# Cross-attention: value product every second step, two banks for the keys, and GpSimd started by VectorE's sums

**Trace summary.** One profiled execution on the slowest core, in us unless ns is written; L12 is line 12 of the kernel. 1 busy time (PEld: TensorE's weight loads), 2 busy tenths in 40 slices (PEclk: granted clock), 3 DMA queues, 4 the chain that ended last, 5 costly groups with the idle time before them and its releaser, 6 DMA issues. The chain is left out here.

```text
span 1699.0 us, 44072 instructions
## 1 busy us (share of the span) xinstructions
PE 1529.6 (90%) x18002; PEld 1291.3 (76%) x18002; DVE 1405.3 (83%) x2505; ACT 1123.5 (66%) x2187; POOL 743.4 (44%) x725
## 2 busy tenths in 40 slices
PE   4989899998639999999999999999999999999456
PEld 4777777776517888888888888888888888888224
DVE  3788888887475889989889889899898898898587
ACT  1666666665336777777777777777777777776474
POOL 0465655565163344444434434534444444343014
PEclk9999999999778999999999999999999999999677
DMA  8000000000032111111111111111111111110001
GB/s 221 1 1 1 1 1 1 2 1 1 26 123 62 40 48 50 51 50 51 43 46 50 50 50 51 41 48 50 50 50 50 39 49 50 51 50 2 1 12 33
DMA packets 43289, 67.91 MB, mean 40 GB/s; under 512 B 9365, under 2 KB 41810, under 8 KB 42962
## 3 DMA queue, kind: packets, MB, share of 16 engines
q1 hardware_dynamic: 43090, 65.11, 13.3%
HBM read 63.26 MB, written 1.84 MB: 38 GB/s over the span
## 5 line engine op out<-in xcount | busy, mean ns | idle before, releaser
L1115 POOL TENSOR_TENSOR xa_CW<-xa_CTX,xa_CH 128x500 fp32r<-128x500 f32 x187 | 306.8, 1641 | 591.5 <-ACT xa_CH L1309 591.5
L1337 DVE TENSOR_TENSOR xl_ACC<-xl_ACC,xl_PB 125x896 f32<-125x896 f32 x320 | 439.1, 1372 | 11.0
L1301 ACT ACTIVATE xl_PB<-banks,xl_BIB,xl_SCB 125x896 f32<-125x896 f32 x384 | 401.3, 1096 | 31.5 <-PE banks L1173 31.5
L1328 DVE TENSOR_SCALAR xl_PB<-xl_PB 125x896 f32<-125x896 f32 x384 | 248.8, 648 | 64.6 <-ACT xl_PB L1301 63.5
L1283 ACT ACTIVATE xl_V<-banks 125x256 f32<-125x256 f32 x384 | 147.9, 385 | 154.8 <-PE banks L1140 154.8
L1140 PE MATMUL banks<-xa_WVhigh,xa_CH 128*125 128x256 f32 x768 | 238.5, 311 | 0.0
L1140 PE MATMUL banks<-xa_WVlow,xa_CH 128*125 128x256 f32 x768 | 215.8, 281 | 0.0
L1140 PE MATMUL banks<-xa_WVhigh,xa_CW 128*125 128x256 f32 x768 | 215.7, 281 | 0.0
L1274 ACT ACTIVATE xl_KXhigh<-banks,xa_bk 128x500 fp32r<-128x500 f32 x192 | 130.5, 680 | 100.1 <-PE banks L1140 100.1
L1189 PE MATMUL banks<-xl_PB,xl_V 125*32 125x112 f32 x6144 | 187.2, 262 | 1.5 <-DVE xl_PB L1328 1.5
L1344 DVE SCALAR_TENSOR_TENSOR xl_KXlow<-banks,xa_bk,xl_KXhigh 128x500 fp32r<-128x500 f32 x192 | 137.4, 716 | 54.9 <-ACT xl_KXhigh L1274 54.1
(11 more groups left out here) (223 smaller groups left out, 3772.9 us busy)
## 6 DMA issues: line engine op xcount, KB each, us to landing
xa_CTX<-in_ctxT SPq DMA_DIRECT2D x93, 500.0 KB, 3.6
fw_QUT<-in_W_quT SPq DMA_DIRECT2D x1, 2048.0 KB, 13.0
fw_WO<-in_W_o SPq DMA_DIRECT2D x1, 2048.0 KB, 18.9
xq_WR<-in_w_gating SPq DMA_DIRECT2D x1, 2048.0 KB, 9.4
X<-in_x SPq DMA_DIRECT2D x1, 1792.0 KB, 9.6
out<-ff_R SPq DMA_DIRECT2D x16, 112.0 KB, 1.9
xa_CTX<-in_ctxT SPq DMA_DIRECT2D x1, 1500.0 KB, 14.8
xq_WL<-in_w_linear SPq DMA_DIRECT2D x1, 1024.0 KB, 11.7
```

Source lines behind the costliest of these rows:

```text
L1115: nc.gpsimd.tensor_tensor(context_piece(CW, i), context_piece(CTX, i), context_piece(CH, i), ALU.subtract).then_inc(ctx_low, 1)
L1301: nc.scalar.activation(PB[t % PR][:, :, :], banks[0:TK, 2 * i:2 * i + KT, 0:QW], ACT.Exp, scale=SCB[j][:, t:t + 1], bias=BIB[j][:, t:t + 1 ...
L1328: nc.vector.tensor_scalar(pt, pt, E_HI, E_LO, ALU.min, ALU.max).then_inc(clipped, 1)
L1337: nc.vector.tensor_tensor(ACC[j][:, :, :], prev[:, :, :], PB[t % PR][:, :, :], ALU.add).then_inc(summed, 1)
```

**Timings so far.**

| | before |
|---|---|
| time, median of 3 runs | 1701.81 us (1698.41 to 1705.91) |
| the profiled execution: its time, its span | 1701.85 us, 1699.0 us |
| busy of the span: TensorE, VectorE, ScalarE, GpSimd | 90%, 83%, 66%, 44% |
| 800 to 1500 us from the start (the loop): TensorE, VectorE, ScalarE, GpSimd busy in each 100 us | 100, 88 to 91, 73 to 74, 44 |
| granted clock of TensorE in that stretch | 1.00 |
| ACC sums on VectorE (320 of one form), mean | 1372 ns, 439.1 us in all |
| CW on GpSimd (187 of one form), mean | 1641 ns, 306.8 us in all |

**Computes.**

```python
k = proj(at, Wk, bk, T); v = proj(at, Wv, bv, T)       # at: context, T = 1500, 16 heads of 16
scores = jnp.einsum('bhsd,bhtd->bhst', q, k) / scale
scores = jnp.clip(scores, -50.0, 50.0)
scores = jnp.where(attend, scores, -10000.0)
scores = jnp.clip(scores, -50.0, 50.0)
probs = jax.nn.softmax(scores, axis=-1)
probs = probs / (probs.sum(axis=-1, keepdims=True) + 1e-08)
ctx = jnp.einsum('bhst,bhtd->bhsd', probs, v)
delta = rs * (ctx @ Wo.T + bo)
delta = (delta - mu) / jnp.sqrt(var + EPS_LN) * ln_gamma + ln_beta
```

**Modification.** The value product of two steps is done at once, in every even step but the first (64 matmuls in place of 32 in every step); for this there are six buffers of V and PB in place of four. The two V tiles of a step share one bank and leave it in one ScalarE copy. The keys alternate between two banks, one of which takes the projection too, now at the end of step 3. ScalarE takes over the first half of reading output and denominators, VectorE reads the second half in one operation, later in the step, and one small copy for each pair is dropped. On GpSimd the context's low part waits for the step's second sum on VectorE, and the spreading of queries goes to u = 3 and u = 4, each behind the step's first sum; the mask columns go to u = 4, and the addition to X comes ahead of the low part of its step (s = 10).

```diff
-PR = 4
+PR = 6
...
-    V_BANK, O_BANK, K_BANK = (4, 5), 6, 7
+    V_BANK, O_BANK, K_BANK = 4, 6, (5, 7)
+    D_BANK = K_BANK[1]
-    PROJECT, NORM, ADD_DELTA = 3, {4: (0, 1), 5: (2,), 6: (3,), 10: (4, 5), 11: (6,)}, (6, 8, 9)
+    PROJECT, NORM, ADD_DELTA = 3, {5: (0, 1), 6: (2,), 7: (3,), 11: (4, 5)}, (7, 8, 10)
+    SPREAD = (3, 4)
...
# GpSimd, in pair(g, first, last)
+                        if u in SPREAD and not (last and j == 1):
+                            pool.wait_ge(summed, b * AC + 2 * u)
+                            spread_queries(ng, nj, b + 1, (SPREAD.index(u),))
+                        if s in ADD_DELTA and not first:
+                            if s not in (j * STEPS + w for w in SPREAD):
+                                pool.wait_ge(summed, b * AC + 2 * u)
+                            add_delta(g - 1, ADD_DELTA.index(s))
+                        if u == SPREAD[1] and not (last and j == 1):
+                            if not (first and j == 0):
+                                pool.wait_ge(exp_done, b * TILES)
+                            mask_columns(ng, nj, b + 1)
                         if more(last, s, C_AHEAD):
                             i = (s + C_AHEAD) % STEPS
                             pool.wait_ge(ctx_high, g * 2 * STEPS + s + 1)
+                            pool.wait_ge(summed, b * AC + 2 * u + 1)
                             nc.gpsimd.tensor_tensor(context_piece(CW, i), context_piece(CTX, i), context_piece(CH, i), ALU.subtract).then_inc(ctx_low, 1)
-                        if not (last and j == 1):
-                            if u == 1:
-                                if not (first and j == 0):
-                                    pool.wait_ge(s_done, b * TILES)
-                                spread_queries(ng, nj, b + 1)
-                            if u == 2:
-                                if not (first and j == 0):
-                                    pool.wait_ge(exp_done, b * TILES)
-                                mask_columns(ng, nj, b + 1)
-                        if s in ADD_DELTA and not first:
-                            add_delta(g - 1, ADD_DELTA.index(s))
...
# TensorE
                 def values_product(n, u):
-                    pe.wait_ge(v_ready, n * 2 + 2)
-                    for i in range(2):
+                    pe.wait_ge(v_ready, n + 1)
+                    for i in range(-2, 2):
                         t = 2 * u + i
                         pe.wait_ge(clipped, n * 2 + i + 1)
...
                             pu = (u - 1) % STEPS
-                            if pu == 0 and not (first and j == 0):
-                                pe.wait_ge(d_read, b)
-                            values_product(n - 1, pu)
+                            if pu == 1 and not (first and j == 0):
+                                pe.wait_ge(o_read, b)
+                            if pu % 2 == 1:
+                                values_product(n - 1, pu)
...
-                            values(n + 1, (u + 1) % STEPS, (0,))
-                        if s == PROJECT and not first:
-                            pe.wait_ge(k_ready, n + K_AHEAD)
-                            project(g - 1)
-                        if more(last, s, 1):
-                            values(n + 1, (u + 1) % STEPS, (1,))
+                            values(n + 1, (u + 1) % STEPS)
                         if more(last, s, K_AHEAD):
-                            pe.wait_ge(k_ready, n + K_AHEAD)
-                            if s == PROJECT and not first:
+                            pe.wait_ge(k_ready, n + K_AHEAD - 1)
+                            if s == PROJECT + 1 and not first:
                                 pe.wait_ge(delta_ready, g)
                             i = (s + K_AHEAD) % STEPS
                             if i % KT == 0:
                                 pe.wait_ge(ctx_low, n + K_AHEAD + KT - C_AHEAD)
                             keys(n + K_AHEAD, i)
+                        if s == PROJECT and not first:
+                            pe.wait_ge(k_ready, n + K_AHEAD)
+                            project(g - 1)
...
# ScalarE
+                def first_heads(b):
+                    act.wait_ge(pv_done, (b * STEPS + STEPS) // 2)
+                    act.wait_ge(den_done, b + 1)
+                    if b:
+                        act.wait_ge(o_read, b)
+                    nc.scalar.activation(OM[:, :, :], output_by_head()[:, :, 0, :], ACT.Copy, scale=D2[:, 0:1]).then_inc(o_half, 1)
...
-                    for i in range(2):
-                        act.wait_ge(v_done, n * 2 + i + 1)
-                        nc.scalar.activation(V[(2 * u + i) % PR][:, :], bank[V_BANK[i]][0:TK, 0:H], ACT.Copy).then_inc(v_ready, 1)
+                    act.wait_ge(v_done, n + 1)
+                    t = 2 * u % PR
+                    nc.scalar.activation(V[:, t:t + 2, :], bank[V_BANK][0:TK, 0:2 * H].rearrange("t (i h) -> t i h", i=2), ACT.Copy).then_inc(v_ready, 1)
```

More of the change, by code:

```diff
@@ L1007, in cross_loop @@
         KX = [sb(f"KX{part}", [P, KT, CL], F32R) for part in ("high", "low")]
-        V = [sb(f"V{i}", [TK, H]) for i in range(PR)]
+        V = sb("V", [TK, PR, H])
         PB = [sb(f"PB{i}", [TK, KT, QW]) for i in range(PR)]
@@ L1015, in cross_loop @@
         ONES = sb("ONES", [TK, 32])
[L1016 to L1019, removed]
+        OM = sb("OM", [P, 2 * KT, S])
+        ODR = sb("ODR", [P, 2 * KT, S])
+        OR, DR = ODR[:, 0:KT, :], ODR[:, KT:2 * KT, :]
         DE = sb("DE", [P, KT, S])
@@ L1026, in cross_loop @@
         DS, DMV, DV, DLN, DR_ = (sb(f"dn_{n}", [T, w]) for n, w in (("stats", 6), ("mv", 2), ("var", 1), ("log", 1), ("rstd", 1)))
-        NS, NMV = sb("n3_stats", [T, 6]), sb("n3_mv", [T, 2])
+        NS = sb("n3_stats", [T, 6])
         dn_stats, dn_aggregated, dn_var, dn_log, dn_rstd = (sem(f"dn_{n}") for n in ("stats", "aggregated", "var", "log", "rstd"))
         dn_ready, affine, x_added = sem("dn_ready"), sem("affine"), sem("x_added")
-        n3_stats, n3_aggregated, n3_kept = sem("n3_stats"), sem("n3_aggregated"), sem("n3_kept")
+        n3_stats, n3_aggregated = sem("n3_stats"), sem("n3_aggregated")
         ctx_in, ctx_high, ctx_low = [sem(f"ctx_in{c}") for c in range(CHUNKS)], sem("ctx_high"), sem("ctx_low")
@@ L1034, in cross_loop @@
         s_done, exp_done, clipped, summed = sem("s_done"), sem("exp_done"), sem("clipped"), sem("summed")
-        pv_done, den_done, o_half, o_read, d_half, d_read, post = (
-            sem(s) for s in ("pv_done", "den_done", "o_half", "o_read", "d_half", "d_read", "post"))
+        pv_done, den_done, o_half, o_read, post = (sem(s) for s in ("pv_done", "den_done", "o_half", "o_read", "post"))
         cn_ready, delta_done, delta_ready = sem("cn_ready"), sem("delta_done"), sem("delta_ready")
         qb_ready, mb_ready, ones_ready = sem("qb_ready"), sem("mb_ready"), sem("ones_ready")
-        DELTA_STEPS = 7
+        DELTA_STEPS = 6
         QB_STEPS = 2
@@ L1048, in pairs, with output_by_head @@
                 body(g, g == 0, g == PAIRS - 1)
+        def output_by_head():
+            return bank[O_BANK][:, 0:2 * KT * PAIR_COLS].rearrange("p (k h s) -> p k h s", k=2 * KT, h=2)
         def half_rows(half):
@@ L1089, in add_delta, with spread_queries @@
                         nc.gpsimd.tensor_tensor(xg, xg, DL[:, :].unsqueeze(1), ALU.add).then_inc(x_added, 1)
-                def spread_queries(g, j, b):
-                    for part in range(2):
+                def spread_queries(g, j, b, parts=(0, 1)):
+                    for part in parts:
                         q = QT[part][:, :, bass.ds(g * T + j * S, S)]
@@ L1097, in spread_queries @@
                             D4[:, :].unsqueeze(1).unsqueeze(3).to_broadcast([P, KT, 4, S]), ALU.mult).then_inc(qb_ready, 1)
-                    pool.wait_ge(qb_ready, b * QB_STEPS + QB_STEPS)
+                        pool.wait_ge(qb_ready, b * QB_STEPS + part + 1)
                 def mask_columns(g, j, b):
@@ L1148, in keys, with values @@
                     c, m = i // KT, i % KT
-                    split_products(bank[K_BANK][:, 0:CK], lambda a, kt: WK[a][:, kt, m * P:(m + 1) * P],
+                    split_products(bank[K_BANK[p % 2]][:, 0:CK], lambda a, kt: WK[a][:, kt, m * P:(m + 1) * P],
                                    lambda a, kt: ctx_parts[a][:, kt, c * CK:(c + 1) * CK]).then_inc(k_done, 1)
-                def values(n, u, tiles, early=False):
-                    for i in tiles:
+                def values(n, u):
+                    if n:
+                        pe.wait_ge(v_ready, n)
+                    for i in range(2):
                         t = 2 * u + i
[L1156 to L1159, removed]
+                        mm = split_products(bank[V_BANK][0:TK, i * H:(i + 1) * H], lambda a, kt: ctx_parts[a][:, kt, t * TK:(t + 1) * TK],
+                                            lambda a, kt: WV[a][:, kt, :])
+                    mm.then_inc(v_done, 1)
```

(71 more changed lines are left out.)

**Estimate beforehand.** The prediction took TensorE to set the loop's pace, with VectorE at 88 to 91% following without holding it up on average. 16 + 3 - 9 gave some 10 us less: 1691 us, 8 times in 10 between 1678 and 1704 us.

**After the run.** Change in run time: -0.37%.

| | before | after |
|---|---|---|
| time, median | 1703.81 us (6 runs, 1698.41 to 1705.99) | 1696.41 us (6 runs, 1691.46 to 1697.68) |
| ratio, 95% interval | | 0.9963 (0.9948 to 0.9978) |
| the profiled execution: its time, its span | 1701.85 us, 1699.0 us | 1696.35 us, 1694.6 us |
| the loop, first to last load for the scores | 1053.95 us (521.64 to 1575.59) | 1051.35 us (521.28 to 1572.63) |
| a pair in the middle of the loop | 66.46 us | 66.40 us |

A forecast was written before the change was run, and what follows sets the result against it.

The forecast's parts named there:

- 16 us of switches saved on TensorE: TensorE's value product: taking 64 matmuls at once saves a 0.17 us weight switch in 96 of 192 steps, 16 us.
- 3 us at the projection: Keys on TensorE no longer queue behind the projection's read: another 2 to 4 us saved, entered as 3.
- 9 us given back by a wait on GpSimd: Step 11's keys on TensorE wait about 0.6 us for GpSimd's low part in each of 15 pairs, costing 9 us.
- likeliest case: Whole kernel: faster by over 0.5%, chance 0.56; within 0.5% had 0.34, slower 0.10.
- scores followed by V at no extra cost: TensorE's steps without a product: scores followed by V were taken to cost no more than scores followed by the product.
- The three terms: Weight switches on TensorE 16 us saved, projection 3 us saved, GpSimd wait 9 us lost: some 10 us less.
- The step of the sum that failed: Step 10: VectorE's first sum ends 2.49 us after the product's start, so GpSimd's low part comes at 8.1 us.
- at least 5.6 us forecast: GpSimd in step 10: query spreading, addition to X, mask copies (1.33 + 1.59 + 1.06 us), plus low part, 1.64 us.
- What was thought not to count: VectorE and ScalarE: shorter output reading and sums no longer meeting GpSimd's work should hardly count; no size given.

**Why the prediction was partly right, and where it failed.**

The prediction was 1691 us, 10 us below the time before, from 16 us of switches saved on TensorE, 3 us at the projection, and 9 us given back by a wait on GpSimd. Measured were 1696.41 against 1703.81 us, inside its range of 1678 to 1704. That it came so near is partly luck: the loop, the only place where gains were forecast, is just 2.6 us shorter in the profiled executions. Its likeliest case, faster by over 0.5%, did not come: the ratio is 0.9963, with an interval of 0.9948 to 0.9978.

**Main cause of the outcome.** The gain on TensorE came nearly as forecast and was mostly given back by one wait in 14 of the 16 pairs of sequences (a pair takes twelve steps, 0 to 11): in step 11 TensorE waits for the context's low part, which GpSimd begins only behind its query spreading, addition to X and mask copies of step 10. Steps 10 and 11 took 11.69 us in place of 10.78, while the other ten steps of a pair gained 1.0 us, so a pair went from 66.46 to 66.40 us. Moving the addition to X alone one step earlier cut the wait from 0.88 to 0.19 us and the time to 1685.83 us (ratio to before 0.9899, 0.9878 to 0.9920).

**The switch of weights.** The prediction had 0.17 us saved in 96 steps, and scores followed by V at no extra cost. The trace shows 0.13 to 0.15 us for two steps, about 13.4 us in all; scores followed by V cost no more, as assumed (V's load begins 0.30 us after the last score load, the product's 0.31 us). The Trainium skill says (TensorEngine Tiling (Array Packing), "Key Properties") that a change of tiling mode drains TensorE; the trace agrees, with V's loads 0.17 us late behind each product in 32-column groups, single or double.

**The projection.** Forecast were 2 to 4 us from keys that no longer queue behind the projection's read; its steps gain 0.28 us beyond the switch, 4.2 us in 15 pairs. With the product back in every step these 0.28 us stayed, while all other steps were as long as before, so the second key bank and the later place of the projection earn it; which of the two is not shown.

**The wait on GpSimd.** This is the term that failed, in size: 0.6 us for each pair, 9 us, was forecast, and steps 10 and 11 took 1.05 us more than they would have without the wait (11.69 in place of 10.64, which is 10.78 before less 0.14), in 14 pairs 14.7 us. The three terms as measured, 13.4 + 4.2 - 14.7, make 2.9 us, and the loop is 2.6 us shorter. The step of the sum that failed was to take VectorE's first sum, behind which GpSimd's row begins, at the place it had in a calm step before, 2.49 us behind the product's start, or 3.99 behind the step's. In step 10 it ended 4.46 us behind the step's start even before the change, and 5.10 in the changed kernel. A second error went the other way: GpSimd's row took 4.84 us against at least 5.6 forecast, since the mask copies took only 0.36 us there. So the low part came 10.02 us behind the step's start where the forecast amounts to 9.6.

**Why that sum was late.** The pairing makes a short step of 4.52 us ahead of step 10, in which VectorE has the same work, and beside GpSimd's query spreading and low part the second sum of step 9 takes 1.70 us and the clip of step 10 takes 1.35. With the product put back into every step, and all else as changed, the second sum of step 9 took 1.71 us as well, but VectorE had caught up before the clip; the first sum of step 10 ended 4.08 us behind the step's start, the wait was gone, and the kernel took 1696.12 us: no more than with the pairing, with a loop even 1.6 us shorter. So the late sum needs the short step, and here the pairing pays back its own gain. How much GpSimd's work adds to the lateness stays open: moving the first query spreading of each sequence one step earlier was to test it, but brought other waits (1722.65 us).

**What was thought not to count.** The prediction said that sums no longer meeting GpSimd's work should hardly matter, since VectorE had not held up TensorE. With GpSimd's work put back to its old places (and the addition to X in step 9) the kernel took 1697.98 us, and TensorE waited 1.04 us in each pair for a clip. With the addition in the same step and GpSimd's new start it took 1685.83 us. GpSimd's new start is therefore worth 12 us with pairs of products: it takes away the wait on VectorE and, with the addition to X in step 10, sets its own. With the product in every step it shows no gain: outside the projection the steps are as long as before (10.75 to 11.13 us for two).

A part of the measured 7.4 us stays open: the profiled loop is 2.6 us shorter, the profiled span 4.4 us, and starts of the loop differ by up to 6.7 us between executions of kernels that are alike up to there.

**What to carry to other kernels.**

When a change shortens the engine that sets the pace, look for the step in which a helper engine has its longest row of work in order, and time that row from its latest starting event, not from a calm step. Gating a helper on another engine's progress adds that engine's lateness to the helper's row. What shortened the wait here was to move one long operation out of that row (0.88 to 0.19 us); putting the awaited operation first and starting it without the gate removed this wait but brought one of 1.04 us on VectorE. A change that makes steps uneven should be read step by step over a whole period, since its gain and its loss can lie in different steps.

**What the runs showed of the hardware.**

Where operations of GpSimd and VectorE ran beside each other, either could take much longer, even small ones: a VectorE clip of 0.62 us took up to 1.75 us, an operation of 0.26 us took 2.04, until two GpSimd operations had ended, and GpSimd's low part rose from 1.27 to 1.71 us where it met VectorE's. The Trainium skill (SBUF — State Buffer, "Who interferes with whom") describes one port pair that the two engines share and that one of them holds for a whole instruction; these rows agree with that. What was not expected is how far this travels: moving one of a sequence's two query spreadings by a step, with the same work in all, cost 26 us (1722.65 against 1696.41).
